# Transposes of gathered rows as pairs of 64-row transposes on the two halves of the array, in two turns

## The edit

Each supertile had 8 transposes of 128 rows (kk 0 and 1, j 0 to 3). It has 16 of 64 rows: a transpose takes one half of the partitions of `pbuf` (rows 0 to 63 or 64 to 127) and writes 64 columns of `pu`. Neighbouring instructions use different halves and different banks; which half goes to which bank is swapped from the first turn to the second. Before the second turn TensorE waits until the last transpose into each bank in the first turn has ended (`s_half`), and it increments a new semaphore (`s_turned`), on which nothing waits, twice.

```diff
                 pe.wait_ge(s_gath[0][par], 16 * J * (pair + 1))
-                for kk in range(HK):
-                    for j in range(J):
-                        at = kk * SE // 2 + j % 2 * P
-                        last = nc.tensor.matmul(pu[:, j // 2, at:at + P], pbuf[:, par, j, kk * P:(kk + 1) * P],
-                                                ident[:, :], is_transpose=True, start=False, stop=(kk == 1 and j % 2 == 1))
+                pe.sem_inc(s_turned, 1)
+                for turn in range(2):
+                    if turn:
+                        pe.wait_ge(s_half, 2 * s + 2)
+                        pe.sem_inc(s_turned, 1)
+                    for kk in range(HK):
+                        for jj in range(2):
+                            for bank in range(2):
+                                h = (bank + turn) % 2
+                                half, at = HALVES[h], kk * SE // 2 + jj * P + h * DE
+                                last = nc.tensor.matmul(pu[:, bank, at:at + DE], pbuf[half, par, 2 * bank + jj, kk * P:(kk + 1) * P],
+                                                        ident[half, half], is_transpose=True, start=False,
+                                                        stop=(turn == kk == jj == 1))
+                                if turn == 0 and kk == jj == 1:
+                                    last.then_inc(s_half, 1)
                 last.then_inc(s_u, 1)
```

More of the change, by code:

```diff
@@ L206, in gnn_program @@
         s_u = sem("s_u")
+        s_half = sem("s_half")
+        s_turned = sem("s_turned")
         s_relu = sem("s_relu")
```

## The computation

```python
ei = jnp.concatenate([x[src], edge_attr], axis=-1)     # 256 + 64 features
core = jnp.maximum(ei @ W1 + b1, 0.0) @ W2 + b2
gate = jax.nn.sigmoid(ei @ Wg + bg)
msg = gate * core
agg = jax.ops.segment_sum(msg, dst, num_segments=x.shape[0])
out = agg + x                                          # then layernorm, gamma, beta
```

## Where the time went without the edit

| what | before |
|---|---|
| median of 3 runs | 3802.12 us (3800.57 to 3802.87) |
| profiled execution, its own time | 3795.16 us |
| its span | 3793.3 us |
| TensorE busy | 3236.0 us, 85% |
| TensorE weight loads | 2774.8 us, 73% |
| VectorE busy | 2581.7 us, 68% |
| GpSimd busy | 2321.9 us, 61% |
| mean granted TensorE clock | 0.97 |

### Its profile

One profiled execution on the slowest core, in us unless ns is written; L12 is line 12 of the kernel. 1 busy time (PEld: TensorE's weight loads), 2 busy tenths in 40 slices (PEclk: granted clock), 3 DMA queues, 4 the chain that ended last, 5 costly groups with the idle time before them and its releaser, 6 DMA issues.

```text
span 3793.3 us, 74506 instructions
## 1 busy us (share of the span) xinstructions
PE 3236.0 (85%) x21136; PEld 2774.8 (73%) x21137; DVE 2581.7 (68%) x3935; ACT 975.9 (26%) x1654; POOL 2321.9 (61%) x2362
## 2 busy tenths in 40 slices
PE   5999999999999997998777778778877778777776
PEld 4999999999999985887665566666655667665654
DVE  6899999999999988886766673333354445444444
ACT  3555555555555544441000000000010000000000
POOL 1666666666666640003776677777777777777775
PEclk8999999999999998998999899999999999999999
DMA  5666666666565553564555557555533333333333
GB/s 169 177 178 176 178 175 175 176 174 174 172 174 172 172 144 112 202 209 155 161 160 153 150 156 169 165 160 161 162 106 105 105 98 103 99 105 105 105 105 114
DMA packets 322745, 569.89 MB, mean 150 GB/s; under 512 B 73896, under 2 KB 218392, under 8 KB 322584
## 3 DMA queue, kind: packets, MB, share of 16 engines
q0 software_dynamic: 137984, 411.19, 38.0%
q1 hardware_dynamic: 182732, 154.33, 12.5%
q10 hardware_dynamic: 1868, 2.52, 0.2%
HBM read 452.43 MB, written 115.41 MB: 150 GB/s over the span
## 4 chain that ended last, share of the span: by engine, by line
PE 64%; DVE 15%; issue 10%; POOL 4%; DMA 3%; DVEq 3%; ACT 1%; SPq 1%; ACTq 0%; POOLq 0%
PE pc L679 14%; PE pa L688 12%; PE pa L727 8%; PE pu L669 5%; DVE tops L1234 5%; PE pu L727 5%; DVE key L1237 4%; PE pg L653 4%; PE pg L727 4%; POOL fa L424 4%; PE pu L661 3%; DMA fa<-proj,gslot 2%; PE pu L785 2%; PE pg L785 1%; DVE onehot L1004 1%
## 5 line engine op out<-in xcount | busy, mean ns | idle before, releaser
L424 POOL DMA_INDIRECT fa<-proj,gslot x1568 | 1492.1, 952 | 876.1 <-issue 768.4
L407 POOL DMA_INDIRECT fa<-ptab,slot x784 | 825.9, 1053 | 545.8 <-issue 296.6
L688 PE MATMUL pa<-fa,onehot 128*128 128x258 f32 x1760 | 459.7, 408 | 219.9 <-DVE onehot L1004 161.0
L1004 DVE SCALAR_TENSOR_TENSOR fa<-pc,base,src_f 128x512 f32<-128x512 f32 x406 | 303.4, 750 | 440.9 <-PE pa L727 318.5
L679 PE MATMUL pc<-ws,hr 128*128 128x256 f32 x4704 | 597.5, 283 | 0.0
L688 PEld LDWEIGHTS pa<-fa,onehot 128*128 128x128 f32 x1760 | 342.0, 200 | 323.8 <-issue 271.5
L679 PEld LDWEIGHTS pc<-ws,hr 128*128 128x128 f32 x4704 | 564.2, 188 | 0.7 <-issue 0.7
L727 PE MATMUL pa<-fa 128*128 128x258 f32 x1568 | 375.2, 381 | 0.0
L727 PEld LDWEIGHTS pa<-fa 128*128 128x128 f32 x1568 | 298.6, 190 | 45.8
L727 PE MATMUL pu<-fa 128*128 128x258 f32 x784 | 199.8, 398 | 106.1 <-DVE acc L1061 82.3
L498 ACT CAST hr<-fa 128x1024 fp32r<-128x1024 f32 x196 | 206.5, 1054 | 319.4 <-DVE fa L1010 319.4
(11 more groups left out here) (152 smaller groups left out, 4780.2 us busy)
## 6 DMA issues: line engine op xcount, KB each, us to landing
proj<-fa SPq DMA_DIRECT2D x400, 256.0 KB, 2.4
fa<-in_ea_t SPq DMA_DIRECT2D x196, 128.0 KB
fa<-proj,gslot POOLq DMA_INDIRECT x1568, 2.8
fa<-ptab,slot POOLq DMA_INDIRECT x784
fa<-in_Wrel SPq DMA_DIRECT2D x32, 256.0 KB, 3.2
ptab<-fa SPq DMA_DIRECT2D x25, 256.0 KB, 2.0
out<-res SPq DMA_DIRECT2D x4, 768.0 KB
res<-in_x SPq DMA_DIRECT2D x1, 1792.0 KB, 20.3
```

Source lines behind the costliest of these rows:

```text
L407: pool.indirect_dma_start(pbuf[:, n % 2, j, :], None, ptab[:, :], bass.IndirectOffsetOnAxis(ap=slot[:, n, j:j + 1], axis=0)).then_inc(s_ga ...
L424: pool.indirect_dma_start(gbuf[:, n, j, 0:H], None, proj[k - 1][:, :], bass.IndirectOffsetOnAxis(ap=gslot[:, at, j:j + 1], axis=0)).then_i ...
L688: last = nc.tensor.matmul(pa[:, bank, 0:width], keys[:, at, j, :], rows[:, j, :], start=(n == 0), stop=(n == len(todo) - 1))
L1004: return nc.vector.scalar_tensor_tensor(out=(onehot0, onehot, onehot2[at // GS])[k][:, at % GS, :, :], in0=nodes, scalar=base[:, bass.ds(b ...
```

## Expected

TensorE was taken to bound the first layer's edge loop. Nothing for the pairs plus 0.25 us for the wait, times 196, made 49 us slower, 3851 us; likeliest 3850 us, range 3765 to 3905.

## Measured

New time over old: 1.0137, so slower.

| what | before | after |
|---|---|---|
| median of 6 runs | 3802.49 us (3796.84 to 3804.04) | 3854.35 us (3848.94 to 3858.32) |
| ratio | | 1.0137, 95% interval 1.0124 to 1.0151 |
| profiled execution: span | 3793.3 us | 3850.1 us |
| first to last start of a transpose (the edge loop) | 85.9 to 1405.6 us | 84.1 to 1452.0 us |
| mean granted TensorE clock | 0.97 | 0.967 |

The kernel is 51.9 us slower, 0.26 us for each of the 196 supertiles. The edge loop is 48 us longer (1367.9 for 1319.8 us), so nearly all of the loss lies there.

A forecast was written before the change was run, and what follows sets the result against it.

The forecast's parts named there:

- TensorE as the limit: First layer's edge loop: added TensorE time shows in full, 196 times; savings show until VectorE is full, about 0.5 us a supertile.
- The pace of a pair: Transposes of a supertile: a pair of 64-row transposes still needs about 106 ns, so the eight pairs save nothing.
- The price of the wait: Between the two turns of transposes: the new wait adds 0.25 us a supertile, 49 us over 196.
- the pace taken off: In the wait's price: 0.11 us subtracted as the pace between transposes that was there anyway.
- The rival that the prediction named: Transposes: both halves' loads run side by side, a pair takes 53 ns, 35 us faster, 3767 us; chance of faster 0.32.

## Review

### Why the direction and the size were right, and two of the steps were not

**TensorE as the limit.** The prediction said that what is added to a supertile's TensorE time shows in full. It did: the edge loop grew by 48.1 us and the kernel by 51.9, and TensorE was busy 599.3 of 600 us before. It also said that savings show until VectorE is full, about 0.5 us a supertile. That was too generous: with the pairs alone, without the wait, the timeline shows 0.34 us less in an ordinary supertile, but the loop gained only 0.20 us a supertile and the kernel 32.6 us (0.17 a supertile), with VectorE at 564 of 600 us.

**The pace of a pair: wrong.** The prediction took a pair of 64-row transposes at the 106 ns of one 128-row transpose, from the reading that the weight load sets the pace in part, "so that the eight pairs save nothing". Inside a turn a pair starts every 60 ns or so, and the eight pairs without a wait took 0.61 us instead of 0.85. The transposes also start 0.24 us after the bias product and no longer 0.33, as their weight loads no longer stand back for it: the first now starts 0.01 us after the bias product (566.41 for 566.40 us), where before it started 0.33 us after it. Together that is 0.34 us a supertile. The trace of the kernel before gave only an upper bound of 118 ns for two loads of 128 columns, from the pairs of the feature products; to take a value near the bound was the mistake. The Trainium skill ("TensorE: Matmul & The Clock Gate", section "LDWEIGHTS (loading the stationary operand)") says that a load's time goes by its columns and not its rows, which by its formula makes an estimate of 107 ns for 128 columns. As a pace the traces don't agree with that figure: in the changed kernel each half of the array gets a load of 128 columns every 60 ns or so, though the record of one is 139 ns long. The Trainium skill, on the same page in "Part 3: Packing small matmuls — row/col tiling", says that matmuls on different row groups run concurrently. The traces agree: the 64-row feature products with 256 columns, which alternate between the halves, start every 59 ns, and the 128-row core products with 256 columns about every 120 ns.

**The price of the wait: mis-sized.** The prediction gave the wait 0.25 us a supertile: the end of the last pair (0.22), the semaphore (0.05, which no row of the kernel before showed), and the load again, less 0.11 for the pace. With the load's record of 141 ns these terms come to 0.30 and not 0.25. The gap itself came about as these terms have it: 0.38 us from the last transpose of the first turn to the first of the second, of which 0.22 is that transpose's record and 0.16 the semaphore and the load together. What was too large is the pace taken off: without the wait the next transpose would start after 0.03 us and not 0.11. So the wait's own gap costs 0.35 us, and from the first to the last start of a supertile's transposes it is 0.83 us with the wait and 0.45 without, 0.38 more (the transposes also start a little slower within each turn).

What the prediction left out is a second gap, behind the second turn. Between the transposes and the core product the instruction stream has a conditional block of further one-hot sums, whose branch takes 0.21 us to pass where the block isn't taken. In the kernel before the stream was past it 0.5 us ahead of the transposes. The wait stops the stream until the first turn has ended, the second turn is only 0.24 us of work, and so the branch starts about when the last pair does. The core product comes 0.06 us behind the end of the branch, 0.26 to 0.39 us after the last pair; with the branch moved behind the core product it comes after 0.15 us, and with the wait away also after 0.15 us. Where the block is taken (23 supertiles of 196), the sums follow the second turn's start after 0.70 to 1.05 us, of which 0.24 is work.

**The sum.** Forecast were 49 us from 0 for the pairs and +0.25 us for the wait; measured were 51.9 us. For an ordinary supertile it is -0.34 for the pairs, +0.38 for the gap at the wait and +0.16 for the gap behind, +0.20 in all, and +0.54 where the block is taken. That makes 47 of the 48.1 us by which the loop grew. The agreement to 4 us is luck: two errors of opposite sign, the pairs at 0 for -0.34 and the wait at 0.25 for 0.54. The rival that the prediction named (the pace falls to half, 0.43 us saved against 0.25) had the mechanism of the pairs right and the time wrong, 3767 us, for want of the same second gap and of the pace taken off too large.

**The main cause,** shown by taking each half of the change alone: the wait in the middle of the transposes, put alone into the kernel before, costs 80.9 us; the pairs without the wait (with the rows going to other columns) gain 32.6 us. Their sum, 48.3, is the change's 51.9 within the uncertainty of the runs, about 7 us for each of the two. The parts don't agree one by one: without the wait TensorE meets other waits, so the pairs gain 32.6 us where 0.34 us a supertile would be 66; and beside the pairs the wait costs 0.54 us in an ordinary supertile, with the 128-row transposes 0.38. Putting two bias matmuls, which TensorE has to do anyway, between the first turn and the wait took 35 us of the loss away.

**Left open:** what limits the pairs alone to 33 of 66 us. VectorE at 94% and waits ahead of the transposes are seen in the trace, neither was isolated. Nor was the kernel run without the two increments of the new semaphore, and the second may matter: with the 128-row transposes and a wait but no increment, the next transpose started 0.06 us after the end of the last one, and in the changed kernel, where wait and increment are one instruction of 51 ns, after 0.16. Those 0.10 us are 20 us over 196 supertiles. Whether the increment or the 64-row pairs make them isn't shown.

### What to carry to other kernels

On an engine without idle time, a wait for its own results costs the whole drain (here 0.38 us from start to start, for 0.03) and also uncovers the instructions behind it that the stream had passed ahead of time: here a branch of 0.21 us that cost nothing while the stream ran ahead of the matmuls. Price both, or put independent matmuls between the last producer and the wait. Look in the trace for where the branch's own record stands: ahead of the matmuls it is free, behind them it is a gap. Fewer and larger matmuls can beat twice as many that run in pairs, if the pairs need an order that the large ones get for free.

### What the runs showed of the hardware

- Two 64-row transposes with 64 moving columns each, on the two halves, with two loads of 128 columns, run at one pair in about 60 ns at a granted clock of 1.00; one 128-row transpose with 128 columns takes 107 ns. So loads of 128 weight columns on each half didn't hold the pace at 107 ns. Whether it fell with the moving columns (128 to 64) or with the rows of a load (128 to 64) no run parts.
- Behind a pair of 64-row matmuls of 512 columns, a 128-row load started 0.33 us after the pair's start (803.51 for 803.18 us); a 64-row load started 0.01 us after it, and its transpose after 0.24 us.
- From the start of the 8 small transposes behind the wait to the next product 0.50 to 0.65 us passed with a branch that isn't taken between them, though the transposes were 0.24 us of it; with the branch elsewhere it was 0.39.
- The record of that branch in TensorE's stream is 208 ns long in most supertiles where the block behind it is skipped, and 77 ns where it is entered; the next matmul starts 0.06 us after the end of the 208 ns.
